# Running ACT and DVE over the block boundaries of a fused attention and ternary feed-forward kernel

**Profiler page.** The page is one execution under the profiler, slowest core; times in us unless marked ns, Lnnn a source line. Parts: engine busy times, 40 slices in busy tenths (PEclk is TensorE's granted clock), DMA queues, the critical chain, the costliest instruction groups (busy, mean ns, idle before and its releaser), DMA issues.

```text
span 1219.6 us, 28830 instructions; the slowest of 8 cores (1209.3 to 1219.6 us)
## 1 busy us (share of the span) xinstructions
PE 1098.4 (90%) x9138; PEld 594.0 (49%) x9138; DVE 884.2 (73%) x1519; ACT 817.4 (67%) x1115; POOL 220.5 (18%) x177
## 2 busy tenths in 40 slices
PE   1669999999989999999969999899999999998788
PEld 1346555666546656655545444344444444443333
DVE  4657878888887888878743788877777777777434
ACT  2459888988879999999967544666666665555000
POOL 1000000000000000000102233143324343333454
PEclk9789999999999999999989999999999999999889
DMA  8546656546545989867683667788888887987364
GB/s 221 170 62 180 159 174 173 175 157 176 161 103 128 202 200 211 213 192 213 206 199 89 205 204 216 211 255 229 239 253 241 261 261 238 259 258 219 104 221 159
DMA packets 126449, 237.64 MB, mean 195 GB/s; under 512 B 44384, under 2 KB 44768, under 8 KB 126304
## 3 DMA queue, kind: packets, MB, share of 16 engines
q1 hardware_dynamic: 120976, 227.06, 64.6%
q0 software_dynamic: 4032, 8.39, 4.8%
q10 hardware_dynamic: 1296, 0.34, 0.1%
HBM read 210.58 MB, written 33.55 MB: 200 GB/s over the span
## 4 chain that ended last, share of the span: by engine, by line
PE 67%; DVE 10%; ACT 9%; issue 6%; DMA 5%; SPq 1%; DVEq 0%; ACTq 0%; POOL 0%; POOLq 0%
PE psC L868 15%; PE psA L886 15%; PE psS L441 12%; ACT probs L359 8%; PE psV L458 6%; PE psQ L393 4%; PE psA L855 4%; PE psQ L409 4%; PE psQ L402 3%; DMA w2q_sb<-w2q_stage 2%; DMA w2q_stage<-qbuf 2%; PE psC L886 1%; DMA xhead<-x 1%; DVE amw L1036 1%; DVE hq L1062 1%
## 5 line engine op out<-in xcount | busy, mean ns | idle before, releaser
L359 ACT ACTIVATE probs<-psS 128x1024 bf16<-128x1024 f32 x512 | 504.4, 1023 | 65.2 <-PE psS L441 52.3
L441 PE MATMUL psS<-qz,kroll 128*128 128x512 bf16 x1024 | 305.9, 380 | 16.5 <-ACT probs L359 12.0
L886 PE MATMUL psA<-w2q_sb,hq 128*128 128x512 bf16 x896 | 219.9, 388 | 28.2 <-DVE hq L1062 20.5
L868 PE MATMUL psC<-xqT,w1q_sb 128*128 128x512 bf16 x1024 | 242.8, 380 | 2.7 <-DVE u_sb L1014 2.7
L458 PEld LDWEIGHTS psV<-v_sb,probs 128*128 128x128 bf16 x4096 | 184.3, 98 | 85.0 <-issue 12.1
L777 POOL TENSOR_TENSOR h_act<-h_act,shb_sb 128x512 f32<-128x512 f32 x128 | 163.1, 1277 | 268.2 <-DVE hq L1062 214.2
L458 PE MATMUL psV<-v_sb,probs 128*128 128x65 bf16 x4096 | 200.1, 194 | 8.0 <-DVE cn L595 7.3
L886 PEld LDWEIGHTS psA<-w2q_sb,hq 128*128 128x128 bf16 x896 | 88.1, 99 | 141.9 <-issue 44.0
L868 PEld LDWEIGHTS psC<-xqT,w1q_sb 128*128 128x128 bf16 x1024 | 99.1, 98 | 119.2 <-issue 4.5
L1011 DVE SCALAR_TENSOR_TENSOR u_sb<-psC,cws,u_sb 128x511 f32<-128x511 f32 x128 | 95.6, 747 | 69.0 <-ACT u_sb L802 68.6
L802 ACT ACTIVATE u_sb<-psC,cws 128x510 f32<-128x510 f32 (+2 forms) x128 | 87.5, 684 | 57.7 <-PE psX L878 56.3
(11 more groups left out here) (104 smaller groups left out, 1043.4 us busy)
## 6 DMA issues: line engine op xcount, KB each, us to landing
strm<-w_t SPq DMA_DIRECT2D x128, 512.0 KB, 4.6
w2q_sb<-w2q_stage SPq DMA_DIRECT2D x224, 256.0 KB, 4.1
w1q_sb<-w1q_stage SPq DMA_DIRECT2D x128, 256.0 KB, 4.3
xhead<-x SPq DMA_DIRECT2D x16, 512.0 KB, 5.4
strm<-x SPq DMA_DIRECT2D x16, 512.0 KB, 4.3
w1q_stage<-qbuf SPq DMA_DIRECT2D x32, 256.0 KB, 5.4
w2q_stage<-qbuf SPq DMA_DIRECT2D x32, 256.0 KB, 4.8
xarea<-x SPq DMA_DIRECT2D x16, 512.0 KB, 5.9
```

The costliest lines, as they stand in the source:

```text
L359: s.activation(out=probs[:, (i % NP) * 1024:(i % NP + 1) * 1024], in_=psS[:, (i % 2) * 1024:(i % 2 + 1) * 1024], func=AF.Exp, scale=0.125, ...
L441: mm = t.matmul(psS[:, (g % 2) * 1024 + hh * 512:(g % 2) * 1024 + (hh + 1) * 512], kTv[:, hp % 2, kc * 128:(kc + 1) * 128], qz[:, (it % 4) ...
L868: mm = t.matmul(mbank(g), w1q_sb[:, b * 1024 + cc * 128:b * 1024 + (cc + 1) * 128], xqTv[:, cc, tb * 512:tb * 512 + 512], start=(cc == 0), ...
L886: return t.matmul(gbank(k, j), hq[:, o:o + 128], w2q_sb[:, (n % NB2) * 1024 + co * 512:(n % NB2) * 1024 + (co + 1) * 512], start=(jc == 0) ...
```

**Starting point.**

| what | value |
|---|---|
| time, median of 3 runs (lowest to highest) | 1222.27 us (1219.41 to 1358.15) |
| the profiled execution: its time, its span | 1221.1 us, 1219.6 us |
| spans of the eight cores | 1209.3 to 1219.6 us |
| mean granted TensorE clock of the cores | 0.975 to 0.981 |
| busy: TensorE, DVE, ACT, POOL | 90%, 73%, 67%, 18% |
| chain that ended last: PE, DVE, ACT, issue, DMA | 67%, 10%, 9%, 6%, 5% |
| TensorE busy, 1030 to 1119 us (inside a block) | 87.40 of 89.00 us |
| TensorE busy, 769 to 798 us (block 0 to 1) | 23.02 of 29.00 us, clock 0.94 |
| TensorE busy, 1119 to 1172 us (end phase) | 35.68 of 53.00 us, clock 0.86 |

**Reference program.**

```python
x = L0_attn_x                                   # (8, 2048, 1024), float32
xn = _layernorm(x)
return x + attn(xn) + ffn(xn)                   # 16 heads of 64; hidden size 4096

def bit_linear(x, w):                           # act_quant: int8 range per row
    return einsum('bsd,hd->bsh', act_quant(x), weight_quant(w))   # weights to -1, 0, 1
def ffn(x):
    h = bit_linear(x, w1)                       # 1024 -> 4096
    h = depthwise_conv1d(h, conv_w, conv_b)     # 3 taps along the tokens
    return bit_linear(silu(h), w2)              # 4096 -> 1024
# act_quant(h): scale = 127 / max|h| over the 4096 features of a token,
# then round(h * scale) / scale
```

**Patch.** ACT's loop becomes one run over all 128 chunks: SiLU trails the center tap by two chunks and the absolute value by three, also over a block boundary, where the old loop emptied both before the next block. On DVE the last two maxima and the fold of a block move behind the first (`jc` = 0) and third (`jc` = 2) `conv` of the next block; after the last block they come behind the first and second of the remaining roundings. On SP the last residual reload is issued 14 weight loads later.

```diff
-        for tb in range(NTB):
-            for jc in range(NJC):
-                if tb >= 1 and jc == 5:
-                    scale_rows(tb - 1)
+        NG = NTB * NJC
+        for g in range(NG + 3):
+            tb, jc = divmod(g, NJC)
+            if 1 <= tb < NTB and jc == 5:
+                scale_rows(tb - 1)
+            if g < NG:
                 center_tap(tb, jc)
-                if jc >= 2:
-                    silu_one(tb, jc - 2)
-                if jc >= 3:
-                    abs_one(tb, jc - 3)
-            silu_one(tb, NJC - 2)
-            abs_one(tb, NJC - 3)
-            silu_one(tb, NJC - 1)
-            abs_one(tb, NJC - 2)
-            abs_one(tb, NJC - 1)
+            if 2 <= g < NG + 2:
+                silu_one(*divmod(g - 2, NJC))
+            if g >= 3:
+                abs_one(*divmod(g - 3, NJC))
         scale_rows(NTB - 1)
...
             evac(ti)
-        amax(0, 14)
-        amax(0, 15)
-        amax_fold(0)
         for tb in range(1, NTB):
...
                 conv(tb, jc)
+                if jc == 0:
+                    amax(tb - 1, 14)
+                if jc == 2:
+                    amax(tb - 1, 15)
+                    amax_fold(tb - 1)
                 if jc == 3:
                     chain(tb - 1)
                 if jc >= 5 and jc % 2 == 1:
                     amax(tb, (jc - 5) // 2)
-            amax(tb, 14)
-            amax(tb, 15)
-            amax_fold(tb)
         for r in range(NPAIR - LAG + 1, NPAIR):
             rnd(r)
+            if r == NPAIR - LAG + 1:
+                amax(NTB - 1, 14)
+            if r == NPAIR - LAG + 2:
+                amax(NTB - 1, 15)
+                amax_fold(NTB - 1)
             if r == NPAIR - 3:
                 chain(NTB - 1)
...
             if n == 2 * NPAIR + 8:
                 out_store(2 * NTB - 3)
                 xr_load(2 * NTB - 2)
+            if n == 2 * NPAIR + 22:
                 xr_load(2 * NTB - 1)
```

**After the run.** The kernel now needs 0.85% less time.

The changed kernel takes 1210.21 us (median of 4 runs, 1208.87 to 1211.05); three of the four runs of the kernel before take 1219.41 to 1222.27 us. The ratio is 0.9915 with a 95% interval of 0.9895 to 0.9936, which is about 10.4 us (the medians of all runs, 1220.94 and 1210.21 us, differ by 10.7): faster beyond doubt, but by less than 2%. The profiled execution took 1209.6 us, its slowest core 1208.0 us; the cores lie between 1199.9 and 1208.0 us.

The account below looks back on a forecast made before the run. The prediction took TensorE to bound the feed-forward blocks; gains of 3, 3, 5 and 5 us sum to 16 us off the profiled 1221.1 us, giving 1205 us, 8 in 10 between 1198 and 1214.

Parts of the forecast that it names:

- sum of 16 us: All gains claimed together, taken off the profiled 1221.1 us.
- four places: First boundary 3 us, two later boundaries together 3 us, end phase 5 us, reloads 5 us.
- Reload: SyncE's reload issues before the last W2 loads: moving the second pair issues weights some 4.5 us sooner, gaining 5 us.
- up to 2 us: TensorE's wait for weights left after the move, behind 2 MB of store and reload.
- Boundaries 1 to 2 and 2 to 3: Two later block boundaries: waits of about 1.53 us each for a rounding behind three maxima and a fold, 3 us gained.
- way to a slower kernel: Transposes wait for the later fold at all three boundaries, some 3 us each; with a persisting weight wait, 1227 us.
- Boundary 0 to 1: First block boundary: 2.7 us tap wait and 1.5 us of half rate won back, 3.0 us tile wait stays; 3 us.
- End phase, roundings first: After the last block: 4.74 us wait becomes about 1.2, 24 matmuls regain full rate, maxima and fold hide; 5 us.

**Why the prediction was right or wrong.**

The prediction was 1205 us (1198 to 1214) with "within 2%" as the likeliest outcome; the kernel takes 1210.2 us. The sum of 16 us had the right sign, and three of its four places gave something; about 10.4 us came.

**The gain has two causes of about the same size.** Moving the last residual reload behind 14 more weight loads gives one half: with that move alone the kernel took 1216.4 us (ratio 0.9957 to the kernel before, about 5 us), and the end phase, the matmuls of the last W2 units, fell from 64.2 to 58.5 us (medians over the cores). The new orders of ACT and DVE give the other: with them alone the kernel took 1215.0 us (ratio 0.9959), with 3.2 us less between the last W1 matmul and the transposes of the last block's maxima, and about 3 us less in blocks 1 to 3.

**Reload: right, size right.** The prediction gave 5 us: SP waits for a store to land before it can issue the second reload, the W2 loads behind it come late, TensorE waits 5.60 us and then runs at half rate. The end phase lost 5.4 us in the median over the cores (4.4 us in the mean): the wait fell by 3.3 us (median 5.0 to 1.7 us), and TensorE's busy time in that stage by 1.2 us (median 57.7 to 56.4 us), as on the slowest core the four matmuls after the wait take 1.02 us instead of 1.87. The remaining wait, at most 2.4 us, is the "up to 2 us" that the prediction left for the store and reload ahead of the weights. One thing was missing: SP's order is only about half of it. With the same reload issued by ACT at about the same time the end phase took 61.8 us, and the weights still came late: 10.2 us from SP's issue to the matmul that waited for them, where it was 8.0 us on the same core with the reload moved away.

**Boundaries 1 to 2 and 2 to 3: right.** The prediction gave 3 us for two waits of 1.53 us for a rounding. They are gone on all eight cores, and blocks 1 to 3 take 3.0 us less. The prediction's way to a slower kernel was that the transposes would wait for the later fold at all three boundaries, some 3 us each. It does not happen at these two: between two W1 chunks TensorE has a W2 pair of 1.73 us to do, and at the last boundary the fold ended 0.30 us before the transposes. (The 1227 us given for that way is not the sum of its terms: three times 3 us on 1221.1 us are 1230 us before any gain is taken off.)

**Boundary 0 to 1: wrong, the step that failed.** The prediction took the 2.7 us wait for DVE's taps, and 1.5 us of half-rate matmuls behind it, for a gain of 3 us, and assumed that the next wait, the 3.0 us for the diagonal tiles, would stay as it was. The boundary takes 21.5 us against 21.1. Here TensorE has no W2 work yet, and what ends the boundary follows the tiles. The prediction says itself that DVE has the same work before them, and that is why little could be won: DVE is busy for 13.0 us (median over the cores) from the last projection to the tiles, before and after, and the tiles are done 14.6 us after the last projection before (14.3 to 16.4 us) and 14.8 us in the changed kernel. In the changed kernel, from the first tap of block 1 at 781.67 us to the tiles, DVE is busy for 10.66 of 11.63 us. The windows view shows it (stretch and its us, then busy us of TensorE, its weight loads, DVE, ACT and POOL, TensorE's granted clock, share and rate of the DMA):

```profile
781.67:793.30 11.63, 7.33 (x29) 3.35 (x28) 10.66 (x19) 7.60 (x17) 0.00 (x0) 0.85 0.78 270
```

TensorE is busy for 7.33 us of it. Running over only put the maxima behind the taps instead of ahead of them; TensorE got its chunks sooner and then stood 4.30 us at the transposes, and the eight matmuls after them took 3.09 us, at half rate. The wait moved; it did not go. This is the prediction's own way to a slower kernel, at one boundary of the three. The half rate that the prediction wanted to win back was not there on most cores either. In the kernel before, the eight matmuls behind the wait for the taps took 3.30 us on the slowest core and over 3 us on two others, but 1.89 us on the other five; in the changed kernel the eight behind the transposes take 3.09 to 3.62 us on all eight cores. The two lines of the slowest cores, first before, then changed:

```profile
784.37 3.30 PE L868 MATMUL psC<-xqT,w1q_sb 128*128 128x512 bf16 x8 [2.66 <-DVE u_sb L1014]
...
790.61 3.09 PE L865 MATMUL psC<-xqT,w1q_sb 128*128 128x512 bf16 x8
```

Letting TensorE do another chunk before the transposes left the tiles at the same moment, 14.83 us after the last projection, and the time at 1208.6 us, no different from the change's; taking 2.1 us of DVE's work away brought the tiles 1.05 us forward. A second thing adds to it: the chunk behind the transposes comes late, ACT takes it up when it comes, and its copy of the scales then starts 1.4 us after the matmuls that it copies; with the other chunk ahead of the transposes this delay was gone and the boundary took 20.1 us.

**End phase, roundings first: right mechanism, too large.** The prediction gave 5 us; the stretch from the last W1 matmul to the last transposes fell from 15.5 to 12.3 us, 3.2 us. The first wait became 1.28 us, as forecast (about 1.2), and the half-rate matmuls are gone, but the maxima and the fold did not hide: waits of 0.66 and 1.38 us came back before the second and third rounding. The timeline of the changed kernel shows why, with POOL's scaling and DVE side by side:

```profile
1120.07 1.22 DVE L1033 TENSOR_TENSOR amw<-amw,ab 128x1024 f32<-128x1024 f32 x1
1120.30 2.11 POOL L777 TENSOR_TENSOR h_act<-h_act,shb_sb 128x512 f32<-128x512 f32 x1 [3.32 <-DVE hq L1059]
...
1121.21 1.49 DVE L1059 TENSOR_SCALAR hq<-h_act,meff,meffneg 128x512 bf16<-128x512 f32 x1
1122.62 1.21 DVE L1033 TENSOR_TENSOR amw<-amw,ab 128x1024 f32<-128x1024 f32 x1
1122.84 2.11 POOL L777 TENSOR_TENSOR h_act<-h_act,shb_sb 128x512 f32<-128x512 f32 x1 [0.43 <-DVE hq L1059]
...
1123.94 1.57 DVE L1037 TENSOR_TENSOR amw<-amw 128x512 f32<-128x512 f32 x1
1125.43 0.53 DVE L1059 TENSOR_SCALAR hq<-h_act,meff,meffneg 128x512 bf16<-128x512 f32 x1
1126.11 1.26 POOL L777 TENSOR_TENSOR h_act<-h_act,shb_sb 128x512 f32<-128x512 f32 x1 [1.15 <-DVE hq L1059]
```

A scaling that meets a maximum takes 2.11 us instead of 1.26, the rounding that meets the scaling 1.49 instead of 0.54, the fold 1.57 instead of 0.69. The new order puts the maxima of DVE where POOL is at work on the next units, and both are slower there. The Trainium skill, page "SBUF — State Buffer", section "SBUF: two separate sides", says that the two engines share a port pair that one of them locks for a whole instruction while the other waits, a DVE operation with two inputs in SBUF among them when POOL's reads SBUF too. The 2.11 us agree nearly: the scaling's own 1.26 us and the 0.99 us that the maximum still had to run are 2.25 us. No run here takes this meeting away, so its share of the missing 1.8 us is argued, not measured.

**What to carry to other kernels.**

When a wait of the bottleneck engine is to be removed, look at how busy the engine that it waits for is until the next point at which the two meet: if that engine has the same work to do until then and hardly a pause, a new order of it only moves the wait. Read a slow stretch on all cores before counting on it: the slowest core need not be typical. A queue that must wait for a store before it can reload holds back every load behind it, so reloads that are needed late belong late in its order; and as the weights stayed late while the reload ran beside them, moving it in time was worth more here (0.9957) than moving it to another queue (0.9974). The gains at separate places of the path added up here (0.9957 times 0.9959 for 0.9915), so each could be measured alone.

**What the runs showed of the hardware.**

The meeting of POOL and DVE was dearer than expected: operations of 0.54 to 1.26 us were lengthened by 0.85 to 0.95 us each. TensorE's clock after a wait was also less regular: the wait for the row-scale chain of 3.27 us in the end phase of the changed kernel was followed by 16 matmuls in 6.50 us, where 3.62 us is the full rate, and in the stretch from 1128.2 to 1144.0 us the granted clock was 0.78; the waits of 1.28, 0.66 and 1.38 us before it left the clock at 1.00. The length of the wait alone does not tell which it will be: with the transposes of block 0 one chunk later TensorE waited the same 2.24 us before its first W2 matmuls on all eight cores, and the eight matmuls behind it took 1.89 us on three cores and 2.48 to 3.49 us on the other five.
